# Elementwise sums of softmax rows ahead of TensorE's sums at the end of a kernel on eight cores, and a shorter split of the score bounds

## What was changed

There are three parts. First, in the second tile, the rows of the last chunks are added elementwise before TensorE sums them. GpSimd reduces the weighted rows of chunk 21 to one row and then the plain rows of chunk 22 to one row; VectorE reduces the weighted rows of chunk 22 to one row and those of chunk 23 to two. TensorE takes the plain rows of chunk 23 unreduced, ahead of the rest, and adds the bias row and the first two of eight blocks of the projection between its sums. Second, the last scaling (`finish` of the second half) and the four blocks of the projection that read it go in two pieces of 256 columns. Third, in `split`, the three bf16 parts come from four GpSimd instructions, with a second fp32 tile for the remainder, in place of five.

```diff
--- before.py
+++ after.py
@@ -726,6 +726,7 @@
         sb = lambda n, s, d=F32: ctx.enter_context(nc.sbuf_tensor("a2_" + n, s, d))
         sem = lambda n, per=1: Count(ctx.enter_context(nc.semaphore("a2_" + n)), per)
         negm = sb("negm", [P, 2, 4])
+        left_of_bound = sb("left_of_bound", [P, 2, 4])
         blocks_max = sb("blocks_max", [P, 2, NB, 4])
         mrows = sb("mrows", [P, 4, P - M_ROW], BF16)
         EX_SLOTS = 6
@@ -754,7 +755,7 @@
         item_psum = sem("item_psum")
         item_taken = sem("item_taken")
         joined = sem("joined")
-        split_step = sem("split_step", 5)
+        split_step = sem("split_step", 4)
         rows_psum = sem("rows_psum")
         rows_added = sem("rows_added")
         st_psum = sem("st_psum")
@@ -828,6 +829,10 @@
             mine = slice(t * P, (t + 1) * P)
             return rq_heads[0:M_ROW, n, hh, mine], rq[0:M_ROW, n, mine], k["head_rows"][0:M_ROW, hh:hh + 1]
 
+        def part_of_bound(part):
+
+            return mrows[:].rearrange("p h r -> p (h r)")[:, 4 * part:4 * part + 3 * (P - M_ROW + 1) + 1:P - M_ROW + 1]
+
         @block.gpsimd
         def _(pool):
             def split(g):
@@ -835,13 +840,14 @@
                 pool.wait_ge(joined.sem, g + 1)
                 if g >= 1:
                     wait_rows_turned(pool, g - 1)
-                for part in range(3):
-                    rows = mrows[:].rearrange("p h r -> p (h r)")[:, 4 * part:4 * part + 3 * (P - M_ROW + 1) + 1:P - M_ROW + 1]
-                    nc.gpsimd.tensor_copy(rows, negm[:, g % 2]).then_inc(split_step.sem, 1)
-                    pool.wait_ge(split_step.sem, split_step.at(g, 2 * part + 1))
-                    if part < 2:
-                        nc.gpsimd.tensor_tensor(negm[:, g % 2], negm[:, g % 2], rows, ALU.subtract).then_inc(split_step.sem, 1)
-                        pool.wait_ge(split_step.sem, split_step.at(g, 2 * part + 2))
+                whole, left = negm[:, g % 2], left_of_bound[:, g % 2]
+                first, second_part, third = (part_of_bound(part) for part in range(3))
+                nc.gpsimd.tensor_copy(first, whole).then_inc(split_step.sem, 1)
+                pool.wait_ge(split_step.sem, split_step.at(g, 1))
+                nc.gpsimd.tensor_tensor(left, whole, first, ALU.subtract).then_inc(split_step.sem, 1)
+                nc.gpsimd.tensor_tensor(second_part, whole, first, ALU.subtract).then_inc(split_step.sem, 1)
+                pool.wait_ge(split_step.sem, split_step.at(g, 3))
+                nc.gpsimd.tensor_tensor(third, left, second_part, ALU.subtract).then_inc(split_step.sem, 1)
 
             def mask(g):
 
@@ -923,7 +929,7 @@
                 return last
 
             def maximum_rows(g):
-                pe.wait_ge(split_step.sem, split_step.at(g, 5))
+                pe.wait_ge(split_step.sem, split_step.at(g, 4))
                 if g < GROUPS:
                     pe.wait_ge(rows_added.sem, g)
                     if g == 3:
@@ -1117,7 +1123,7 @@
                 nc.vector.tensor_reduce(blocks_max[:, g % 2, u], item_bank(i).rearrange("p (h c) -> p h c", h=4), X, ALU.max).then_inc(item_taken.sem, 1)
                 if u == blocks_of(g) - 1:
                     if g >= 2:
-                        dve.wait_ge(split_step.sem, split_step.at(g - 2, 5))
+                        dve.wait_ge(split_step.sem, split_step.at(g - 2, 4))
                     dve.wait_ge(item_taken.sem, maxima_taken(i))
                     nc.vector.tensor_reduce(negm[:, g % 2], blocks_max[:, g % 2, 0:u + 1].rearrange("p b h -> p h b"), X, ALU.max,
                                             negate=True).then_inc(joined.sem, 1)
@@ -1231,6 +1237,9 @@
         ev_summed = sem("ev_summed", N)
         invert_step = sem("invert_step", 4)
         finished = sem("finished", 2)
+        finished_piece = sem("finished_piece", 2)
+        pool_folded = sem("pool_folded", 6)
+        vector_folded = sem("vector_folded", 5)
         o_psum = sem("o_psum", 1)
         added = sem("added", 1)
         stored = ctx.enter_context(nc.semaphore("b_stored"))
@@ -1241,6 +1250,16 @@
         def all_tiles(tile):
             for it in range(TILES):
                 tile(it, it % 2, it == 0, it == TILES - 1)
+
+        def rows_used(c, r):
+
+            half, j0, _n = CH[c]
+            return min(FIRST, C - FIRST * half - (j0 + r))
+
+        def fold_row(engine, ring, c, into, of):
+
+            rows, n = chunk(ring, c), rows_used(c, of)
+            return engine.tensor_tensor(rows[:, into, 0:n], rows[:, into, 0:n], rows[:, of, 0:n], ALU.add)
 
         def chunk_flat(ring, c):
             return ring[:, c % ring.shape[1], 0:ROWS * CH[c][2] * H]
@@ -1264,6 +1283,24 @@
                 dve.wait_ge(invert_step.sem, invert_step.at(it, 2 * half + 2))
                 dve.wait_ge(ev_summed.sem, ev_summed.at(it, 16 if half == 0 else N))
                 nc.vector.tensor_tensor(oT[:, half], ps[:, ACC_BANK + 2 * half], rden[:, half], ALU.mult).then_inc(finished.sem, 1)
+
+            def finish_pieces():
+
+                dve.wait_ge(invert_step.sem, invert_step.at(TILES - 1, 4))
+                dve.wait_ge(ev_summed.sem, ev_summed.at(TILES - 1, N))
+                for piece in range(2):
+                    cols = slice(piece * HALF // 2, (piece + 1) * HALF // 2)
+                    nc.vector.tensor_tensor(oT[:, 1, cols], ps[:, ACC_BANK + 2, cols], rden[:, 1, cols], ALU.mult).then_inc(finished_piece.sem, 1)
+
+            def fold_last():
+
+                dve.wait_ge(ev_done.sem, ev_done.at(TILES - 1, N))
+                fold_row(nc.vector, ev_ring, N - 2, 0, 1).then_inc(vector_folded.sem, 1)
+                fold_row(nc.vector, ev_ring, N - 2, 2, 3).then_inc(vector_folded.sem, 1)
+                dve.wait_ge(vector_folded.sem, vector_folded.at(0, 2))
+                fold_row(nc.vector, ev_ring, N - 2, 0, 2).then_inc(vector_folded.sem, 1)
+                fold_row(nc.vector, ev_ring, N - 1, 0, 1).then_inc(vector_folded.sem, 1)
+                fold_row(nc.vector, ev_ring, N - 1, 2, 3).then_inc(vector_folded.sem, 1)
 
             def residual(it):
                 dve.wait_ge(o_psum.sem, o_psum.at(it, 1))
@@ -1328,7 +1365,8 @@
             multiply(0, 0, 3, True)
             small.vector_scale(dve, 1, side_bank)
             all_tiles(tile)
-            finish(TILES - 1, 1)
+            fold_last()
+            finish_pieces()
             residual(TILES - 1)
             small.vector_stats(dve, F2_1, 1)
             small.vector_norm(dve, F2_1, 1)
@@ -1343,7 +1381,23 @@
                 for c in range(N):
                     second.pool_shift(pool, it, c)
 
+            def fold_weighted(c):
+                pool.wait_ge(ev_done.sem, ev_done.at(TILES - 1, c + 1))
+                fold_row(nc.gpsimd, ev_ring, c, 0, 1).then_inc(pool_folded.sem, 1)
+                fold_row(nc.gpsimd, ev_ring, c, 2, 3).then_inc(pool_folded.sem, 1)
+                pool.wait_ge(pool_folded.sem, pool_folded.at(0, 2))
+                fold_row(nc.gpsimd, ev_ring, c, 0, 2).then_inc(pool_folded.sem, 1)
+
+            def fold_plain(c):
+                pool.wait_ge(ev_done.sem, ev_done.at(TILES - 1, c + 1))
+                fold_row(nc.gpsimd, p_ring, c, 0, 1).then_inc(pool_folded.sem, 1)
+                fold_row(nc.gpsimd, p_ring, c, 2, 3).then_inc(pool_folded.sem, 1)
+                pool.wait_ge(pool_folded.sem, pool_folded.at(0, 5))
+                fold_row(nc.gpsimd, p_ring, c, 0, 2).then_inc(pool_folded.sem, 1)
+
             all_tiles(tile)
+            fold_weighted(N - 3)
+            fold_plain(N - 2)
 
         @block.scalar
         def _(act):
@@ -1429,12 +1483,12 @@
             def vals(it, part):
                 second.linear(ps[:, V_BANK + part], it, 2, part).then_inc(v_psum.sem, 1)
 
-            def add_up(ring, bank, c):
+            def add_up(ring, bank, c, left=None, closing=(15, N - 1)):
 
 
                 half, j0, n = CH[c]
                 rows = chunk(ring, c)
-                for r in reversed(range(ROWS)) if n == ROWS else range(ROWS):
+                for r in left or (reversed(range(ROWS)) if n == ROWS else range(ROWS)):
                     j = j0 + r
                     valid = min(FIRST, C - FIRST * half - j)
                     for b in range(0, valid, IB):
@@ -1442,7 +1496,7 @@
                         width = (hi - b) * H
                         last = nc.tensor.matmul(ps[0:width, bank, b // IB * P:(b // IB + 1) * P],
                                                 rows[:, r, b:hi].rearrange("p i h -> p (i h)"), k["ident"][:],
-                                                start=j == 0 and b == 0, stop=c in (15, N - 1) and r == ROWS - 1 and hi == valid,
+                                                start=j == 0 and b == 0, stop=c in closing and r == (left or range(ROWS))[-1] and hi == valid,
                                                 is_transpose=True, skip_group_check=True)
                 return last
 
@@ -1451,8 +1505,6 @@
```

(37 more changed lines are left out.)

## What the kernel has to compute

```python
# first attention: softmax over keys of q k, whose exponents are bounded by the row's maximum
att = jax.nn.softmax(jnp.where(causal, att, -jnp.inf), axis=-1)

# _L0_attn_b_ref: per token s and head h, over C = 64 queries q and keys k
scores = jnp.einsum('bshq,bshk->bshqk', Q, K)
scores = jnp.where(jnp.triu(jnp.ones((C, C), dtype=bool), 1), -jnp.inf, scores)
w = jax.nn.softmax(scores, axis=-1)
attn = jnp.einsum('bshqk,bshk->bshq', w, V)
return attn.reshape(b, s, HID) @ Wo + bo        # HID = H * C = 1024

x = x + _L0_attn_a_ref(_layernorm(x), ...)
x = x + _L0_ffn_ref(_layernorm(x), ...)
x = x + _L0_attn_b_ref(_layernorm(x), ...)
x = x + _L0_ffn_ref(_layernorm(x), ...)
```

## Where the time went without the edit

| what | value |
|---|---|
| time, median of 3 runs | 311.52 us (310.99 to 311.8) |
| time of the profiled execution | 309.49 us |
| span of the profile, slowest core | 307.6 us (all cores 305.9 to 307.6) |
| busy share TensorE / VectorE / ScalarE / GpSimd | 84% / 85% / 52% / 64% |
| granted TensorE clock, 282 to 303 us of the span | 1.00 |
| granted TensorE clock, 303 to 307.6 us of the span | 0.56 |
| GpSimd busy from 290 us on | 0 us |

### One profiled run, no edit

How to read it: one execution, slowest core, us unless ns; L and a number is a source line. 1 busy time by engine, 2 the same in 40 slices (tenths; PEclk the granted TensorE clock), 3 DMA queues, 4 the chain that set the end, 5 groups by cost and what they waited for, 6 DMA issues and landing times.

```text
span 307.6 us, 7080 instructions; the slowest of 8 cores (305.9 to 307.6 us)
## 1 busy us (share of the span) xinstructions
PE 258.8 (84%) x2912; PEld 203.7 (66%) x2912; DVE 262.1 (85%) x362; ACT 158.9 (52%) x283; POOL 196.5 (64%) x159
## 2 busy tenths in 40 slices
PE   0817899899999988598789999996988987989972
PEld 0515566666665544287689589775787976978961
DVE  2767787998887596989999999999999999999922
ACT  2331566567786556367666254472444454446322
POOL 3014555433221111999999999958999999999500
PEclk9987999999999999969999999999999999999997
DMA  6942229000000000000000000000000000000000
GB/s 149 206 114 55 76 57 297 17 2 5 2 6 0 2 2 2 0 2 0 0 3 0 3 0 2 0 2 1 0 2 0 2 0 2 0 3 0 11 0 9
DMA packets 6368, 7.97 MB, mean 26 GB/s; under 512 B 2976, under 2 KB 4928, under 8 KB 6208
## 3 DMA queue, kind: packets, MB, share of 16 engines
q1 hardware_dynamic: 5760, 6.78, 8.5%
q10 hardware_dynamic: 576, 0.74, 1.0%
HBM read 5.39 MB, written 0.13 MB: 18 GB/s over the span
## 4 chain that ended last, share of the span: by engine, by line
DVE 26%; PE 21%; issue 10%; ACT 2%; DVEq 0%; POOL 0%; POOLq 0%
PE ps L1443 16%; DVE b_ev_ring L1308 14%; DVE b_p_ring L709 10%; PE ps L638 2%; PE ps L1460 1%; PE ps L639 1%; ACT b_p_ring L1390 1%; PE ps L583 0%; PE ps L518 0%; DVE s_bn L483 0%; DVE s_g L562 0%; PE ps L473 0%; DVE b_low L684 0%; DVE b_m L683 0%; DVE s_oh L436 0%
## 5 line engine op out<-in xcount | busy, mean ns | idle before, releaser
L718 POOL TENSOR_TENSOR b_p_ring<-b_p_ring,b_m 128x2048 f32<-128x2048 f32 (+7 forms) x48 | 156.0, 3291 | 5.7 <-DVE b_p_ring L709 3.9
L1390 ACT ACTIVATE b_p_ring<-b_p_ring 128x2048 f32<-128x2048 f32 (+7 forms) x48 | 66.7, 1412 | 44.9 <-POOL b_p_ring L718 44.8
L709 DVE TENSOR_TENSOR b_p_ring<-ps,b_key 128x2048 f32<-128x2048 f32 (+7 forms) x48 | 79.7, 1665 | 0.5 <-PEq L725 0.5
L1308 DVE TENSOR_TENSOR b_ev_ring<-b_p_ring,ps 128x2048 f32<-128x2048 f32 (+7 forms) x48 | 79.2, 1661 | 0.4 <-ACT b_p_ring L1390 0.4
L1443 PE MATMUL ps<-k_first,b_ev_ring 128*128 128x128 f32 (+3 forms) x576 | 71.5, 274 | 8.2 <-DVE b_ev_ring L1308 7.9
L1443 PE MATMUL ps<-k_first,b_p_ring 128*128 128x128 f32 (+3 forms) x576 | 73.4, 278 | 4.4 <-ACT b_p_ring L1390 4.4
L1117 DVE TENSOR_REDUCE a_blocks_max<-ps 128x4 f32<-128x512 f32 x96 | 62.3, 685 | 15.2 <-PE ps L905 9.4
L1443 PEld LDWEIGHTS ps<-k_first,b_ev_ring 128*128 128x128 f32 (+3 forms) x576 | 62.0, 135 | 13.1 <-DVE b_ev_ring L1308 11.5
L1443 PEld LDWEIGHTS ps<-k_first,b_p_ring 128*128 128x128 f32 (+3 forms) x576 | 64.3, 138 | 7.6 <-ACT b_p_ring L1390 4.8
L1108 ACT ACTIVATE b_p_ring<-ps 128x512 f32<-128x512 f32 (+1 forms) x96 | 44.6, 490 | 20.3 <-PE ps L959 15.4
L840 POOL CAST a_mrows<-a_negm 128x4 bf16<-128x4 f32 x48 | 9.7, 202 | 56.4 <-DVE a_negm L1122 54.3
(11 more groups left out here) (150 smaller groups left out, 209.3 us busy)
## 6 DMA issues: line engine op xcount, KB each, us to landing
k_wqkv<-in_wqkv SPq DMA_DIRECT2D x1, 2048.0 KB, 10.8
rk<-rows_k SPq DMA_DIRECT2D x12, 96.0 KB, 3.2
a_x_keys<-in_x_keys SPq DMA_DIRECT2D x2, 256.0 KB, 6.3
k_wo<-in_wo SPq DMA_DIRECT2D x1, 512.0 KB, 10.6
k_small<-in_small ACTq DMA_DIRECT2D x1, 419.5 KB, 8.0
rk<-in_rk_rows SPq DMA_DIRECT2D x1, 384.0 KB, 10.9
rq_heads<-in_rq_rows SPq DMA_DIRECT2D x1, 384.0 KB, 13.3
rk<-rows_k SPq DMA_DIRECT2D x12, 32.0 KB, 2.5
```

Source lines behind the costliest of these rows:

```text
L709: self.nc.vector.tensor_tensor(self.chunk(self.p_ring, c), self.over_rows(queries, c), self.over_queries(self.key[:, it % 2, j0:j0 + ROWS, ...
L718: self.nc.gpsimd.tensor_tensor(pc, pc, self.over_rows(self.m[:, half].rearrange("p i h -> p (i h)"), c), ALU.subtract).then_inc(self.shift ...
L1308: nc.vector.tensor_tensor(chunk(ev_ring, c), chunk(p_ring, c), over_queries(values(c), c), ALU.mult).then_inc(ev_done.sem, 1)
L1390: nc.scalar.activation(pc, pc, ACT.Exp).then_inc(exp_done.sem, 1)
```

## Measured

The edit hardly moved the run time (-0.43%).

The changed kernel takes 308.9 us (median of 22 runs, 307.84 to 314.92), the kernel before 310.8 us (22 runs); the ratio is 0.9957 with a 95% interval of 0.9941 to 0.9972. By the ratio the change saves 1.3 us (0.43% of 310.8), with an interval of 0.9 to 1.8 us. The profiled execution took 310.23 us and the spans of its cores lie between 303.7 and 307.7 us. The medians are of all runs and lie 1.9 us apart, while every ratio here leaves out the disturbed runs of either kernel, and the text goes by the ratio.

What follows compares the result with a forecast made beforehand. TensorE was taken to bound the end, followed by a serial chain of small steps. Gains of 1.3 us at the end and 1.1 in the first attention sum to 2.4, from 311.5 to 309.1 us, range 307.8 to 310.6.

Steps and rivals of the forecast that it cites:

- 1.3 from the end: Kernel's end: projection finishes near 296.9 us in place of 298.2, moving the end one for one, 1.3 us gained.
- The split, forecast 1.1 us: First attention: each split loses one instruction of 0.20 us and one wait, together 0.28; nine waits, counted as 1.1 us.
- where VectorE takes over: First attention: several TensorE waits are only about 0.2 us and VectorE's maxima take over, so under the 2.5 us maximum.
- GpSimd's adds set TensorE's restart: Kernel's end: GpSimd's six adds of chunks 21 and 22 end near 293.2 us, and TensorE waits for them.
- 40 transposing matmuls become 12: Sums at the kernel's end: fewer matmuls at 0.118 us each, 3.3 us less of TensorE's work.
- From the restart to the residual, forecast 3.45 us: After TensorE's wait: 3 matmuls 0.35, bias 0.3, two blocks 0.5, 7 matmuls 0.8, six blocks 1.5 us.
- The six last blocks of the projection: End of the projection: six blocks take 1.5 us, where all eight take 2.05.
- ScalarE's inversion would be over by then: Kernel's end: the inversion starts no earlier than before and is over by the projection's end near 296.9 us.
- I count no loss for a TensorE that idles earlier: Kernel's end: TensorE's earlier idling costs no clock; counted as no loss.
- The clock of 1.00 was taken to hold to 303 us: Kernel's end: TensorE's full clock of 1.00 lasts to 303 us.
- The strongest way to the other side: GpSimd's adds slow beside VectorE's, TensorE's idle 1.5 us halves its speed, VectorE absorbs the split's gain: 312.6 us; slower, chance 0.04.

Runs made afterwards that it cites:

- run 16: Not a follow-up run: the words belong to "a short chain that is run 16 times", said of the split's instructions; no measured time belongs to it.

## Review

### Why the prediction held in direction and overstated the gain

The forecast was 309.1 us in a range of 307.8 to 310.6, 2.4 us faster: 1.3 from the end and 1.1 from the first attention. Measured are 308.9 us and a ratio of 0.9957 (0.9941 to 0.9972), a gain of 1.3 us. That the forecast time lies only 0.2 us off is luck: it started from 311.5 us where the kernel before measured 310.8 in the comparison, and it overstated the gain, and the two errors cancel.

**The main cause of the gain**, for the larger part of it, is the shorter split of the bounds in the first attention. With it alone the kernel took 0.9962 of the time before (0.9927 to 0.9997); with everything else of the change and the old split, 0.9988 (0.9952 to 1.0023). These intervals overlap, and the profiles tell the parts apart. The shorter split brings the first attention from 93.88 to 92.54 us, through TensorE's waits for GpSimd's parts, which fall from 4.0 us in 8 waits to 2.4 us in 4; with the old split put back it took 93.91. Net of what the next stage gives back it is worth 0.83 us, and the end 0.59. The spans of all cores in the runs behind these ratios agree: their median was 306.9 us before, 305.8 with the shorter split alone, 306.8 with the rest alone, and 305.05 with both.

**The split, forecast 1.1 us.** The way it was reckoned (each split 0.28 us shorter, less where VectorE takes over) had the mechanism right and its size low: a split became 0.35 us shorter (1.29 to 0.94), since the third of the four instructions starts before the second has ended, and the stage gained 1.34 us. What the forecast left out came some ten microseconds behind that stage. The first chunks of the second attention then ran at a granted clock of 0.50 for longer (core 0 with the shorter split alone: 0.50 in place of 0.95 between 128 and 130 us, and 0.65 in place of 0.85 from 132 to 136), and the second attention up to its last three chunks took 168.09 us in place of 167.58. The net is 0.83 us.

**GpSimd's adds set TensorE's restart: right.** The six adds were put at 5.15 us after the start of VectorE's last three chunks, and TensorE restarted after 5.20. The forecast also said that at the end 40 transposing matmuls become 12, 3.3 us less. It did not draw the consequence: 15 of the 28, those that GpSimd's adds replace, are 1.8 us of TensorE's work in a stretch in which it then stood still for 1.6. With those sums left on TensorE, unreduced, it had no wait there, and the residual came after 9.17 us in place of 9.34. GpSimd's adds were worth nothing.

**From the restart to the residual, forecast 3.45 us: the term that was mis-sized.** It took 4.14 us (292.11 to 296.25). The terms of the forecast lead to 296.65 us, where it wrote 296.9 and a gain of 1.3; by its own terms the gain would have been 1.55. The six last blocks of the projection were put at 1.5 us, back to back; they took 1.91. Their last eight matmuls wait for VectorE's scaled pieces, and VectorE could start scaling only once the seven sums before them had ended. The pieces of 256 columns took 0.42 us each, and this chain of sum, scaling, projection was not in the sum. The rest, 0.3 us, is spread over the steps before. So the end gained 0.84 us to the residual and not 1.3. That ScalarE's inversion would be over by then was right: it ended at 293.95 us, the sums at 294.47. Only 0.2 of the 0.84 us come from sums that end sooner (7.56 in place of 7.75 us after the start of the last three chunks, with the bias row and two blocks of the projection now done among them); the rest lies between the last sum and the residual, 1.78 us in place of 2.43. What VectorE's adds, the new order and the two pieces are worth one by one was not measured.

**"I count no loss for a TensorE that idles earlier": the step that failed.** The clock of 1.00 was taken to hold to 303 us. That was so on the slowest core alone; on the other seven it fell between 300.3 and 300.9 us already before the change. After the change it fell about 2.3 us behind the residual on core 0 (298.5), before the router's two matmuls, which took 0.70 us in place of 0.44, and the steps behind the residual took 7.69 us in place of 7.44. This quarter of a microsecond is not the price of the wait: with the wait filled by 14 matmuls it stayed (7.70), and with those sums left on TensorE too (7.69). Why the clock now falls 2.5 us behind the residual (median of eight cores) and not 3.7 is not settled. A lost clock ahead of the projection costs more, and is rare: on 2 of 24 profiled cores that have the wait of 1.6 us the clock went to 0.50 within 2 us of TensorE's restart, and the residual came after 10.63 us in place of 9.34; of 16 in which TensorE had work there, on none. Since the slowest of eight cores is the metric, one such core is enough; in the change's own profile it was the slowest. With the wait stretched from 1.60 to 4.76 us all eight cores lost the clock, and 2.7 of the 5.9 us by which the residual was late went with it. That the wait of 1.6 us is what cost the clock on the two cores is likely, and not shown. The Trainium skill, "TensorE: Matmul & The Clock Gate", section "HAM oscillation — how this bites in real kernels", describes a kernel in which TensorE comes back at the lower clock from each wait for a DMA between its bursts of matmuls. By that description the longer wait here had to lose the clock, and the trace agrees: 4.76 us, 8 of 8 cores.

**The sum.** 1.34 - 0.51 + 0.84 - 0.25 = 1.42 us by the medians of the profiles; the runs give 1.3. Against the forecast of 2.4 the split is 0.24 better, and the clock in the second attention (0.51), the end (0.46) and the clock behind the residual (0.25) are worse. The strongest way to the other side, 312.6 us, had GpSimd's adds slowed by VectorE's and a lost clock. GpSimd's adds were not slowed by much (TensorE's restart came 0.05 us late); it was VectorE's that slowed, off the path. The lost clock was seen, on few cores.

**Still open.** The kernels in which TensorE had work in place of the wait measured 0.9900 (0.9865 to 0.9935, wait filled) and 0.9915 (0.9874 to 0.9957, sums left on TensorE), below the change's 0.9957. Their typical cores are not faster by that much: up to the residual 0.0 and 0.17 us in the profiles, and in the median span of a core over the runs behind the ratios 304.8 and 304.6 us against 305.05. A good part of the gap lies in the kernel before, against which each was timed: on the chip of these two its slowest core took 309.2 us in the median, on the chip on which the full change was repeated 308.1, though its median core took 306.9 on both. Rarer early falls of the clock can be another part; that is not shown.

### What to carry to other kernels

Before moving sums from a busy engine to a slower one, compare when the slower engine delivers with when the busy one would have been done by itself; here 1.8 us of matmuls became a wait of 1.6 us, and a longer wait, of 4.8 us, cost the clock on every core. In a serial tail, price each handover (last sum, scaling, projection) and not the engines' work alone. Read where the clock falls on all cores, not on the slowest alone: here the slowest was the exception. A single instruction less in a short chain that is run 16 times and waited for in half of them was worth more in the profiles (0.83 us net) than the large rework of the end (0.59).

### What the runs showed of the hardware that was not expected

VectorE's adds whose two inputs lie in SBUF took twice as long while GpSimd was adding: 975 and 1022 ns for 304 and 272 elements, and 474 and 433 ns in the kernel without GpSimd's adds. The other three of its five adds, which began after GpSimd had ended, took the same time in both kernels (288 elements: 457 and 459 ns). VectorE's five adds cost 3.02 us in place of 1.93. It was off the path here: TensorE did not wait for them in either kernel. The Trainium skill, "SBUF — State Buffer", section "Who interferes with whom", says that a VectorE instruction with two SBUF inputs contends with a GpSimd instruction that reads SBUF; by that rule the trace agrees. GpSimd's own adds did not suffer in the same measure: 836 ns for 304 elements, near the estimate of 0.8 us from its rate before.

An instruction saved in one stage can come back as clock in the next: the second attention up to its last three chunks took 0.5 us more on the cores on which the low clock at its start lasted longer, before the change on 2 cores of 8 and after it on 7.

A fall of the clock cost here only what TensorE had on the path right behind it. Over 64 profiled cores the steps behind the residual took 7.43 to 7.46 us where the clock fell 2.87 us or more after the residual, and 7.51 to 7.85 us where it fell sooner.
